# One norm for two layers, on ScalarE, and a bf16 split for four rows at a time

**Profile.** The page is one execution under the profiler, slowest core; times in us unless marked ns, Lnnn a source line. Parts: engine busy times, 40 slices in busy tenths (PEclk is TensorE's granted clock), DMA queues, the critical chain, the costliest instruction groups (busy, mean ns, idle before and its releaser), DMA issues. The chain is left out here.

```text
span 1233.2 us, 14736 instructions
## 1 busy us (share of the span) xinstructions
PE 1048.7 (85%) x4822; PEld 527.9 (43%) x4822; DVE 886.0 (72%) x1669; ACT 567.6 (46%) x1156; POOL 559.9 (45%) x542
## 2 busy tenths in 40 slices
PE   5786789999985999997997979899898997969573
PEld 3454455554432555553443434344343443323131
DVE  4758889980446677877106787796968869898984
ACT  3557778860223000000135655566556656767441
POOL 0000000000110000000006989798898979999993
PEclk9666789999997999998998989999899998888887
DMA  8648888940000000000012333243343433434441
GB/s 285 208 124 286 288 301 287 321 170 1 1 1 9 1 1 1 1 1 1 18 45 77 121 111 129 92 150 119 110 134 103 139 94 129 151 120 134 145 136 36
DMA packets 64385, 141.20 MB, mean 114 GB/s; under 512 B 8744, under 2 KB 13616, under 8 KB 64304
## 3 DMA queue, kind: packets, MB, share of 16 engines
q1 hardware_dynamic: 64304, 140.22, 34.7%
HBM read 137.57 MB, written 2.62 MB: 114 GB/s over the span
## 5 line engine op out<-in xcount | busy, mean ns | idle before, releaser
L1747 POOL TENSOR_TENSOR z<-big 128x512 f32<-128x512 f32 x184 | 228.8, 1272 | 17.0 <-PE bank L1593 16.6
L1593 PE MATMUL bank<-z,ident 128*128 128x512 f32 x368 | 194.1, 662 | 44.9 <-DVE z L1801 39.3
L694 PE MATMUL bank<-big,z 128*128 128x512 fp8e4 x768 | 185.4, 389 | 11.4 <-DVE z L834 7.7
L721 PE MATMUL bank<-z,big 128*128 128x388 bf16 x1024 | 171.1, 329 | 18.1 <-DVE z L777 18.1
L1705 ACT ACTIVATE bank<-big,alog 128x512 f32<-128x512 f32 x256 | 166.3, 684 | 37.6 <-DVE big L1783 24.1
L434 PE MATMUL bank<-big,z 128*128 128x512 fp8e4 x672 | 161.9, 387 | 0.2 <-DVE big L622 0.2
L511 ACT ACTIVATE z<-z 128x1024 f32<-128x1024 uint32 x128 | 134.7, 1054 | 40.4 <-DVE q_mem L551 40.2
L1794 DVE TENSOR_TENSOR_SCAN bank<-bank,state,z 128x512 f32<-128x512 f32 x94 | 116.3, 1279 | 38.9 <-ACT bank L1705 17.1
L622 DVE CAST big<-bank 128x1024 fp8e4<-128x1024 bf16 x96 | 117.1, 1221 | 33.7 <-PE bank L458 32.5
L721 PEld LDWEIGHTS bank<-z,big 128*128 128x128 fp8e4 x1024 | 99.7, 97 | 89.4 <-DVE z L777 18.4
L1593 PEld LDWEIGHTS bank<-z,ident 128*128 128x128 f32 x368 | 74.7, 210 | 137.8 <-DVE z L1801 64.6
(11 more groups left out here) (204 smaller groups left out, 1320.7 us busy)
## 6 DMA issues: line engine op xcount, KB each, us to landing
z<-in_adj_dram SPq DMA_DIRECT2D x128, 512.0 KB, 4.9
big<-bc_rows SPq DMA_DIRECT2D x256, 256.0 KB, 3.5
out_dram<-q_mem SPq DMA_DIRECT2D x8, 256.0 KB, 2.5
z<-in_L_gnn_conv_w_dram SPq DMA_DIRECT2D x1, 512.0 KB, 3.6
bc_rows<-big SPq DMA_DIRECT2D x8, 64.0 KB, 2.3
win<-in_L_gnn_w_in_dram SPq DMA_DIRECT2D x1, 256.0 KB, 2.7
wout<-in_L_gnn_w_out_dram SPq DMA_DIRECT2D x1, 128.0 KB
big<-in_L_gnn_W_dram SPq DMA_DIRECT2D x1, 64.0 KB, 1.8
```

What stands on the lines that cost most here:

```text
L694: last = nc.tensor.matmul(l3_bank(k)[:, :], z1[:, jb, part * D:(part + 1) * D], at8[:, 4 * k:4 * k + 4, jb, :], start=(i == 0), stop=(i == ...
L721: last = nc.tensor.matmul(bank[r % 8][:, 0:ZW], at8[:, r, jb, :], z2[:, jb, 0:ZW], start=(jb == 0), stop=(jb == T - 1))
L1593: nc.tensor.matmul(Y[h][:, :], ident[:, :], w_pairs[pair(t)][h], start=first_of_chunk(t), stop=last_of_chunk(t)).then_inc(m["summed"], 1)
L1747: nc.gpsimd.tensor_tensor(w_pairs[pair(t)][h], own(c)["dtu"][h], bs[t % BUFS], ALU.mult)\
```

**Old kernel.**

| what | value |
|---|---|
| median of three runs (lowest, highest) | 1224.63 us (1222.34, 1227.65) |
| profiled execution, its span | 1235.63 us, 1233.2 us |
| TensorE busy, VectorE busy, GpSimd busy, share of the span | 85%, 72%, 45% |
| first and last start of layer 1's matmuls (L721) | 384.9 us, 555.6 us |
| first and last start of VectorE's sum of the three parts (L801) | 406.0 us, 571.1 us |
| VectorE's waits for the power -1/2 (L794 for L715) | 18.0 us, 16 times |
| GpSimd, power of 128x4 (L715); its plain 128x4 products (L1719) | 1.01 us; 0.20 us |
| ScalarE, norm of one 128x128 tile in layer 0 (L501) | 0.48 us |
| GpSimd busy per 30.8 us slice from 690 us on, in tenths | 8 or 9 |

**Task.**

```python
def _layernorm(x, axis=-1, eps=1e-05):
    m = jnp.mean(x, axis=axis, keepdims=True)
    v = jnp.var(x, axis=axis, keepdims=True)
    return (x - m) / jnp.sqrt(v + eps)
...
        e = jnp.where(mask, jnp.exp(logits - m), 0.0)      # layer 1
        weights = e / jnp.where(s > 0, s, 1.0)
        return weights @ inputs
...
        sens = sensitivity(dist_matrix, MU, SIGMA)         # layer 2
        weights = jnp.where(dist_matrix < CUTOFF, sens, 0.0)
        return weights @ msg
...
        h = jax.nn.relu(adj @ x @ gcn_w + gcn_b)           # layer 3, then a Mamba block
...
    x = _layernorm(x + _L1_gnn_ref(x, adj, L1_gnn_H_v), axis=-1)
    x = _layernorm(x + _L2_gnn_ref(x, adj, L2_gnn_W, L2_gnn_B), axis=-1)
    x = _layernorm(x + _L3_gnn_ref(x, adj, ...), axis=-1)
```

**Patch.** Both norms are done as one: the output is (x - mean) times (v (1 + eps) + eps^2)^(-1/2), which is what norming twice gives. VectorE's work for a tile ends with one set of statistics; two small operations of it are dropped and the check's count is taken along in a copy of four values. For each group GpSimd makes the power and the bias, ScalarE norms the four tiles and makes the first two bf16 parts, 512 columns at a time, and VectorE makes the two differences, 512 columns at a time, between the tiles of the next group. TensorE's first 56 matmuls of layer 3 stay ahead of the check's sum and the next 28 go behind it.

```diff
--- before.py
+++ after.py
@@ -219,7 +219,10 @@
         g_rd = sem("g_rd")
         g_var = sem("g_var")
         g_rstd = sem("g_rstd")
-        g_one = sem("g_one")
+        g_pow = sem("g_pow")
+        g_norm = sem("g_norm")
+        g_hi = sem("g_hi")
+        g_res = sem("g_res")
         win_in = sem("win_in")
         i_in = sem("i_in")
         i_end = sem("i_end")
@@ -702,6 +705,7 @@
             with nc.Block() as block:
                 tmp = [[z1f[:, (2 * i + k) * CH:(2 * i + k + 1) * CH] for k in range(2)] for i in range(2)]
                 wt = st_a
+                res = qf[:, CH:2 * CH]
 
                 @block.sync
                 def _(sp):
@@ -710,9 +714,13 @@
 
                 @block.gpsimd
                 def _(pool):
-                    for k in range(2 * NC):
+                    for k in range(NC):
+                        four = slice(4 * k, 4 * k + 4)
                         pool.wait_ge(g_var, k + 1)
-                        nc.gpsimd.tensor_tensor(den1[:, :], mvs[:, :, 1], neg_half[:, 0:4], ALU.pow).then_inc(g_rstd, 1)
+                        nc.gpsimd.tensor_tensor(st_b[:, four], mvk[:, four, 1], neg_half[:, 0:4], ALU.pow).then_inc(g_pow, 1)
+                        nc.gpsimd.tensor_tensor(nbk[:, four], mvk[:, four, 0], lnc[:, 1, :], ALU.mult).then_inc(g_pow, 1)
+                        pool.wait_ge(g_pow, 2 * k + 2)
+                        nc.gpsimd.tensor_tensor(nbk[:, four], nbk[:, four], st_b[:, four], ALU.mult).then_inc(g_rstd, 1)
 
                 @block.tensor
                 def _(pe):
@@ -733,12 +741,13 @@
                             pe.wait_ge(g_rd, r - 7)
                         neighbours(r, range(T))
 
-                    pe.wait_ge(g_z, L3_EARLY)
+                    pe.wait_ge(g_z, NC - 1)
                     pe.wait_ge(g_rd, T - 7)
-                    pe_l3(0, 0, 3 * L3_EARLY)
+                    pe_l3(0, 0, 2 * L3_EARLY)
                     pe.wait_ge(mis_col, 1)
                     pe.wait_ge(g_rd, T)
                     nc.tensor.matmul(bank[7][0:1, 0:1], cs[:, 3:4], half[:, :], start=True, stop=True).then_inc(mis_tot, 1)
+                    pe_l3(0, 2 * L3_EARLY, 3 * L3_EARLY)
 
                 @block.scalar
                 def _(act):
@@ -748,6 +757,18 @@
                             act.wait_ge(e_res, 2 * g + 1 + part)
                             nc.scalar.copy(z2[:, 4 * g:4 * g + 4, part * D:(part + 1) * D],
                                            v4(tmp[g % 2][part])).then_inc(e_hi, 1)
+                    for k in range(NC):
+                        act.wait_ge(g_rstd, k + 1)
+                        if k == 0:
+                            act.wait_ge(e_z, NC)
+                        for r in range(4 * k, 4 * k + 4):
+                            last = nc.scalar.activation(xs[:, r, :], xs[:, r, :], ACT.Identity, scale=st_b[:, r:r + 1],
+                                                        bias=nbk[:, r:r + 1])
+                        last.then_inc(g_norm, 1)
+                        act.wait_ge(g_norm, k + 1)
+                        nc.scalar.copy(z1[:, 4 * k:4 * k + 4, 0:D], xs[:, 4 * k:4 * k + 4, :]).then_inc(g_hi, 1)
+                        act.wait_ge(g_res, k + 1)
+                        nc.scalar.copy(z1[:, 4 * k:4 * k + 4, D:2 * D], v4(res)).then_inc(g_hi, 1)
 
                 @block.vector
                 def _(dve):
@@ -777,64 +798,51 @@
                             nc.vector.tensor_tensor(z2[:, 4 * k:4 * k + 4, 2 * D:3 * D], v4(tmp[k % 2][1]),
                                                     z2[:, 4 * k:4 * k + 4, D:2 * D], ALU.subtract).then_inc(e_z, 1)
                     dve.wait_ge(e_z, NC)
-                    v = qf[:, 0:D]
+                    v, ddall = qf[:, 0:D], qf[:, D:2 * D].rearrange("p (t k) -> p t k", k=4)
                     dd = den1b
-                    stats = [0]
-
-                    def stat(q, r):
-                        seq(nc.vector.bn_stats(bn[:, q, :], xs[:, r, :]))
-                        seq(nc.vector.bn_aggr(mvs[:, q, :], bn[:, q, :]))
-
-                    def spread():
-                        nc.vector.tensor_scalar(mvs[:, :, 1], mvs[:, :, 1], EPS, None, ALU.add).then_inc(g_var, 1)
-                        stats[0] += 1
-                        dve.wait_ge(g_rstd, stats[0])
-
-                    def norm(q, r):
-                        seq(nc.vector.tensor_scalar(xs[:, r, :], xs[:, r, :], mvs[:, q, 0:1], den1[:, q:q + 1],
-                                                    ALU.subtract, ALU.mult))
+
+                    def row(r):
+
+                        dve.wait_ge(g_mm, r + 1)
+                        seq(nc.vector.tensor_reduce(v, bank[r % 8][:, 0:3 * D]
+                                                    .rearrange("p (k d) -> p d k", k=3), AX_X, ALU.add))
+                        nc.vector.tensor_copy(ddall[:, r, :], bank[r % 8][:, 3 * D:ZW]).then_inc(g_rd, 1)
+                        dve.wait_ge(g_rd, r + 1)
+                        seq(nc.vector.tensor_reduce(dd[:, 0:1], ddall[:, r, 0:3], AX_X, ALU.add))
+                        seq(nc.vector.scalar_tensor_tensor(out=dd[:, 1:2], in0=dd[:, 0:1], scalar=0.0, in1=dd[:, 0:1],
+                                                           op0=ALU.is_le, op1=ALU.add))
+                        seq(nc.vector.reciprocal(dd[:, 2:3], dd[:, 1:2]))
+                        seq(nc.vector.scalar_tensor_tensor(out=xs[:, r, :], in0=v, scalar=dd[:, 2:3],
+                                                           in1=xs[:, r, :], op0=ALU.mult, op1=ALU.add))
+                        seq(nc.vector.bn_stats(bn[:, 0, :], xs[:, r, :]))
+                        seq(nc.vector.bn_aggr(mvk[:, r, :], bn[:, 0, :]))
+
+                    def z_res(k):
+                        dve.wait_ge(g_hi, 2 * k + 1)
+                        nc.vector.tensor_tensor(v4(res), xs[:, 4 * k:4 * k + 4, :], z1[:, 4 * k:4 * k + 4, 0:D],
+                                                ALU.subtract).then_inc(g_res, 1)
+
+                    def z_lo(k):
+                        dve.wait_ge(g_hi, 2 * k + 2)
+                        nc.vector.tensor_tensor(z1[:, 4 * k:4 * k + 4, 2 * D:3 * D], v4(res),
+                                                z1[:, 4 * k:4 * k + 4, D:2 * D], ALU.subtract).then_inc(g_z, 1)
 
                     for k in range(NC):
+                        four = slice(4 * k, 4 * k + 4)
                         for q in range(4):
-                            r = 4 * k + q
-                            dve.wait_ge(g_mm, r + 1)
-                            seq(nc.vector.tensor_reduce(v, bank[r % 8][:, 0:3 * D]
-                                                        .rearrange("p (k d) -> p d k", k=3), AX_X, ALU.add))
-                            seq(nc.vector.tensor_copy(cnt[:, r:r + 1], bank[r % 8][:, ZW - 1:ZW]))
-                            nc.vector.tensor_reduce(dd[:, 0:1], bank[r % 8][:, 3 * D:3 * D + 3], AX_X, ALU.add)\
-                                .then_inc(g_rd, 1)
-                            dve.wait_ge(g_rd, r + 1)
-
-                            seq(nc.vector.tensor_scalar(dd[:, 1:2], dd[:, 0:1], 0.0, None, ALU.is_le))
-                            seq(nc.vector.tensor_tensor(dd[:, 2:3], dd[:, 0:1], dd[:, 1:2], ALU.add))
-                            seq(nc.vector.reciprocal(dd[:, 3:4], dd[:, 2:3]))
-                            seq(nc.vector.scalar_tensor_tensor(out=xs[:, r, :], in0=v, scalar=dd[:, 3:4],
-                                                               in1=xs[:, r, :], op0=ALU.mult, op1=ALU.add))
-                            stat(q, r)
-                        if k == NC - 1:
-
-                            seq(nc.vector.tensor_scalar(cnt[:, :], cnt[:, :], ONE_BITS, None, ALU.mult))
-                            seq(nc.vector.tensor_tensor(cnt[:, :], cnt[:, :], den[:, :], ALU.not_equal))
-                            nc.vector.tensor_reduce(cs[:, 3:4], cnt[:, :], AX_X, ALU.add).then_inc(mis_col, 1)
-                        spread()
-                        for q in range(4):
-                            norm(q, 4 * k + q)
-
-
-                        for q in range(4):
-                            stat(q, 4 * k + q)
-                        spread()
-                        for q in range(4):
-                            r = 4 * k + q
-                            norm(q, r)
-                            res = qf[:, D:2 * D]
-                            seq(nc.vector.tensor_copy(z1[:, r, 0:D], xs[:, r, :]))
-                            seq(nc.vector.tensor_tensor(res, xs[:, r, :], z1[:, r, 0:D], ALU.subtract))
-                            seq(nc.vector.tensor_copy(z1[:, r, D:2 * D], res))
-                            nc.vector.tensor_tensor(z1[:, r, 2 * D:3 * D], res, z1[:, r, D:2 * D], ALU.subtract)\
-                                .then_inc(g_z, 1)
-                            dve.wait_ge(g_z, r + 1)
-
+                            row(4 * k + q)
+                            if q == 1 and k:
```

(11 more changed lines are left out.)

**Forecast.** Layer 1 was taken as bounded by TensorE, with VectorE's lag paid at its end. Savings of 7.67, 2.6 and 2.2 us moved the stage's end by 12.3 us, giving 1212.3 us, range 1207.5 to 1217.5.

**Effect.** Faster: a run takes 1.2% less time than it did.

The changed kernel takes 1210.88 us (median of four runs, 1209.50 to 1212.85) against 1225.21 us (median of four, 1222.34 to 1227.65). The ratio is 0.9877 with a 95% interval from 0.9853 to 0.9902: 14.3 us faster.

The account below looks back on a forecast made before the run.

Parts of the forecast that it names:

- layer 1 itself is bounded by TensorE: Inside layer 1: TensorE busy 40.00 of 40.00 us, VectorE 31.42, so faster VectorE work can't shorten that stretch.
- needs as long for a tile as TensorE, so the lag stays: In layer 1: VectorE starts when four tiles are finished, keeps TensorE's pace, and its constant lag opens as an end gap.
- The gap of 7.67 us: Between layer 1 and layer 3: TensorE idles until tile 27 is split; all 7.67 us saved.
- The slow start of the 84 matmuls: Layer 3's 84 matmuls on TensorE run without a slow start, 18.5 us instead of 21.1: 2.6 us saved.
- The wait for the flag: After layer 3's 84 matmuls: TensorE's wait from 584.74 us to VectorE's flag goes, 2.2 us saved.
- The last group: Beside layer 3's matmuls: its way through VectorE, GpSimd, ScalarE and two differences takes some 10 us, shorter than 18.5.
- all behind the branch moves with it: After the stage: everything that follows hangs on the branch and moves earlier by 12.3 us.
- The strongest way to a slower kernel: The GpSimd-paced scan, some 570 us, takes 3% longer: 17 us against 12.3, ending about 1230; slower by over 0.5%: chance 0.03.
- the move of the stage's end: End of the stage, when the flag is written: moves from 586.94 to about 574.6 us, 12.3 us.
- the three terms: At layer 3's start: gap 7.67 us, slow start of 84 matmuls 2.6 us, wait for the flag 2.2 us.

**Why the prediction was right, and where its steps were off.**

**Main cause.** Before, VectorE came to the end of layer 1 with a group of tiles in arrears, and TensorE waited for it on both sides of layer 3's first 84 matmuls. With the change VectorE needs less time for a group than TensorE, the arrears are gone, and TensorE runs through. Measured from layer 1's first matmul to the first one behind the branch, the stage shrinks from 203.3 to 190.4 us: 12.9 us of the 14.3 by which the medians differ. By parts, from the two traces:

| part of the stage, us | before | after | saved |
|---|---|---|---|
| layer 1's matmuls | 171.1 | 170.9 | 0.2 |
| gap between layer 1 and layer 3 | 7.67 | 0 | 7.7 |
| 84 matmuls of layer 3, with the check's sum between them after the change | 21.13 | 18.52 | 2.6 |
| from their end to the first matmul behind the branch | 3.46 | 1.03 | 2.4 |

That it is VectorE's pace and nothing else of the change was shown from both sides. Making the norm once, and leaving everything else on VectorE, took 1211.65 us with a stage of 191.0; leaving both norms on VectorE and moving only the split to ScalarE took 1210.39 us with a stage of 192.1. Either half alone removes the gap, so the halves don't add. With VectorE's sum of the three parts made six times instead of once in the changed kernel, which sets VectorE back to 22.3 us a group, the gap returned and the kernel took 1235.63 us. The gap was 22.28 us there, longer than before at nearly the same pace, because the changed kernel makes a group's last difference only behind the third tile of the next group.

**That layer 1 itself is bounded by TensorE, and that VectorE's faster work can't shorten it, held:** 171.1 and 170.9 us. Almost 68 us of VectorE's freed time are now spent waiting for those matmuls.

**That VectorE "needs as long for a tile as TensorE, so the lag stays", and that this lag opens as the gap, was off.** VectorE was slower, and the lag grew. The timeline of before shows the first sum of successive groups (start us, us):

```profile
406.03 0.56 DVE L801 TENSOR_REDUCE q_mem<-bank 128x128 f32<-128x384 f32 x1 [4.24 <-PE bank L721]
...
428.60 0.56 DVE L801 TENSOR_REDUCE q_mem<-bank 128x128 f32<-128x384 f32 x1
...
451.11 0.56 DVE L801 TENSOR_REDUCE q_mem<-bank 128x128 f32<-128x384 f32 x1
...
541.09 0.56 DVE L801 TENSOR_REDUCE q_mem<-bank 128x128 f32<-128x384 f32 x1
```

From 406.03 to 541.09 are six groups, 22.5 us each, against TensorE's 171.1 / 8 = 21.4. Each group added 1.1 us, about 8 us over the seven groups up to the last one, and that is the gap. By an estimate from these rows, seven groups at TensorE's pace would have ended at 406.0 + 7 x 21.4 = 555.8 us, when layer 1 did (555.94): a lag that only stays opens no gap ahead of layer 3. First and last sum (406.0 and 571.1 us) spread over 31 tiles give 5.3 us a tile and hide this, because tiles within a group follow each other at 2.5 us. TensorE, with eight banks to fill, never waited for VectorE inside layer 1. The error did not hurt the sum, which was read from the gap itself. After the change the lag was gone by the sixth tile, and from there on VectorE waited for TensorE.

**The gap of 7.67 us, forecast as wholly gone, is gone.**

**The slow start of the 84 matmuls, forecast at 2.6 us, measured 2.6.** Behind the gap of before, the clock granted to TensorE averaged 0.73 of full speed from 563 to 575 us, between its two levels of 1.2 and 2.4 GHz (TensorE's busy us, then PEclk):

```profile
core 0: us, PE busy (x), PEclk, DMA share, GB/s
563.00:575.00 12.00, 11.39 (x40) 0.73 0.00 1
575.00:585.00 10.00, 9.85 (x48) 1.00 0.00 0
```

After the change it stays at its upper level, 2.4 GHz, as this window shows (busy us of each engine, then PEclk):

```profile
core 0: us, PE busy (x) PEld busy (x) DVE busy (x) ACT busy (x) POOL busy (x), PEclk, DMA share, GB/s
542.00:552.00 10.00, 10.00 (x50) 4.66 (x48) 4.05 (x14) 2.89 (x6) 1.38 (x3) 1.00 0.01 2
```

In the changed kernel with VectorE's sum made six times, behind the gap of 22.28 us, the matmuls start at half rate, which the weight loads show that go with them, one every 0.43 us:

```profile
576.58 0.15 PEld L697 LDWEIGHTS bank<-big,z 128*128 128x128 bf16 x1 [0.28 <-issue]
577.00 0.15 PEld L697 LDWEIGHTS bank<-big,z 128*128 128x128 bf16 x1 [0.28 <-issue]
577.43 0.15 PEld L697 LDWEIGHTS bank<-big,z 128*128 128x128 bf16 x1 [0.28 <-issue]
```

The Trainium skill, page "TensorE: Matmul & The Clock Gate", section "Wait — 56ns, not 53.3ns?", gives 426.7 ns from start to start at 512 columns for 1.2 GHz and 215.7 ns for 2.4 GHz. The traces agree with both: 0.43 us here, and with the norm made once alone, where no gap lay ahead, 84 matmuls took 18.29 us and 36 took 7.94 us, 0.216 us for each of the 48 more. The slow start did not grow with the gap: 2.6 us behind 7.67 us, 2.4 us behind 22.28 us.

**The wait for the flag, forecast at 2.2 us, measured 2.4.** The last group was taken to need some 10 us beside 18.5 us of matmuls. From VectorE's first touch of the last tile to the end of the split it was 8.5 us (543.07 to 551.52). The small rest is the way through the branch, 1.03 us behind TensorE's last matmul where 1.26 us behind the flag had been carried over. The new place of the check's sum has a hand in it: with the sum behind all 84 matmuls TensorE waited 1.6 to 1.7 us at the branch.

**That all behind the branch moves with it held.** From the first matmul behind the branch to the end of the span it was 645.0 us before and 645.2 us after. The strongest way to a slower kernel, a scan that meets another phase of clock or transfers and takes 3% longer, did not come about.

**The term that was short.** Forecast were 12.3 us, the move of the stage's end (the three terms add up to 12.5); the stage gave 12.9, the medians 14.3 with an interval from about 12 to 18 us. The stretch ahead of layer 1, which the change doesn't touch, took from 369.7 to 384.9 us over six traces, and differed by 8.7 us between two traces of the kernel before, so that what the medians show beyond the stage's 12.9 us is within its scatter. What makes that stretch scatter was not tried. Taking each trace's stage from the median of its kernel leaves 1021.9 us (before), 1020.5 (after), 1020.6 (the norm made once alone), 1018.3 (the split on ScalarE alone) and 1020.3 (the changed kernel with the sum made six times): the stage carries nearly all of what the kernels differ by.

**What to carry to other kernels.**

Here an engine that follows TensorE tile by tile cost nothing while banks were free, but what it had fallen behind by was paid at the end of the stage, once, and with a slower start of the matmuls behind the gap. So look at the end of the stage and not at busy shares: find the gap there, and compare the follower's pace for a group (22.5 us here) with TensorE's (21.4). Once the follower needs less time than TensorE, further relief of that engine brings next to nothing: making the norm once takes some 40 us off VectorE, the whole change some 95 (an estimate from the groups' lengths), and the stage differed by 0.6 us between the two. The Trainium skill, page "Perfetto Trace Analysis", section "Optimization Strategies" (under DMA performance), says to work on the engines that TensorE waits for; the trace agrees, with 7.67 us of such waiting ahead of layer 3 and its half-rate start behind it.

**What the runs showed of the hardware.**

Two things were not expected. The time from the start to layer 1's first matmul varied by 15 us over the six traces with the same instructions ahead of it; in the first 100 us the transfers moved between 210 and 253 GB/s and the clock granted to TensorE lay between 0.76 and 0.86 of full speed on average. In all six traces the faster these transfers, the earlier layer 1: 210 GB/s with 384.9 us, 222 with 381.5, 235 with 376.2, 246 with 373.8, 252 with 372.0, 253 with 369.7. The 43 GB/s between the first and the last are 4.3 MB in 100 us, and at the 288 GB/s that the kernel before moved in its second 100 us these take about 15 us, an estimate that comes to the whole scatter; what slowed the transfers isn't shown. And the GpSimd power of 128x4 values takes 1.01 us where a product of the same size takes 0.20, so that the new chain of power, bias and product costs 1.45 us a group (545.63 to 547.08) in place of two powers that VectorE stood waiting for.
